# Attention's weighted values: 32x32 row-tiled products in place of zero-filled 128x128 products

### What is the reference?

```python
ar = jnp.einsum('bhnd,bhmd->bhnm', qr, kr) + jnp.einsum('bhnd,bhmd->bhnm', qi, ki)
ai = jnp.einsum('bhnd,bhmd->bhnm', qi, kr) - jnp.einsum('bhnd,bhmd->bhnm', qr, ki)
mag = jnp.sqrt(ar ** 2 + ai ** 2 + 1e-08) * HD ** (-0.5)
w = jax.nn.softmax(mag, axis=-1)                  # (b, 8, 4, 4)
out_r = jnp.einsum('bhnm,bhmd->bhnd', w, vr)      # the weighted values
out_i = jnp.einsum('bhnm,bhmd->bhnd', w, vi)
attn_r = out_r @ Wo_r.T + bo_r
attn_i = out_i @ Wo_i.T + bo_i
```

### Which lines change?

The weighted values of each 32x32 block become a product of its own: 32 rows of V (32 x 128 as weights) and 32 columns of `spread`. The four row tiles r write to four different banks, and four heads share these four banks, 128 columns each. `spread` holds the blocks alone, so it is no longer cleared, and the transposes take all 128 partitions at once: 2 a chunk in place of 8. There is one signal for four heads in place of one for each. The copy and the subtraction read a head from four banks, in pieces of 32 columns. ScalarE waits before each copy until VectorE has done all subtractions but the last one asked for. The output projection's first product waits for 8 subtractions (4 before), and the scores for all 16.

```diff
--- before.py
+++ after.py
@@ -912,13 +912,21 @@
         total = m.sb("total", [P, H * G])
         weight = m.sb("weight", [P, H * G, N])
         apart = m.sb("apart", [P, H * G, 32])
-        spread = m.sb("spread", [P, H * G, P])
+        spread = m.sb("spread", [P, H * G, 32])
         b_col = m.sb("b_col", [P, 2, DT])
-        banks = [m.bank(f"bank{i}") for i in range(8)]
-
-        def av_bank(h):
-
-            return banks[(h + 4) % 8]
+        psum = ctx.enter_context(nc.psum_tensor("attn_psum", [P, 8, 512], F32))
+        banks = [psum[:, i, :] for i in range(8)]
+
+        def av_banks(h):
+
+            first = 4 - h // 4 * 4
+            return psum[:, first:first + 4, P * (h % 4):P * (h % 4) + P]
+
+        def of_head(part, h):
+            return av_banks(h)[part].rearrange("p r (g x) -> p r g x", g=G)
+
+        def by_tile(o):
+            return o.rearrange("p (g r x) -> p r g x", g=G, r=4)
 
         b_landed, w_landed = m.sem("b_landed"), m.sem("w_landed")
         q_landed, v_landed = [m.sem(f"q_landed{i}") for i in range(2)], m.sem("v_landed")
@@ -926,7 +934,7 @@
         pair_done, masked_done, score_done = m.sem("pair_done"), m.sem("masked_done"), m.sem("score_done")
         step, mag_done, exp_done, apart_done = m.sem("step"), m.sem("mag_done"), m.sem("exp_done"), m.sem("apart_done")
         sum_done = m.sem("sum_done")
-        spread_done, cleared, negated, repeated = m.sem("spread_done"), m.sem("cleared"), m.sem("negated"), m.sem("repeated")
+        spread_done, negated, repeated = m.sem("spread_done"), m.sem("negated"), m.sem("repeated")
         av_done, o_hi_done, o_lo_done = m.sem("av_done"), m.sem("o_hi_done"), m.sem("o_lo_done")
         wo_done, out_done = m.sem("wo_done"), m.sem("out_done")
         stored = [m.sem(f"stored{i}") for i in range(2)]
@@ -953,7 +961,7 @@
                         sp.dma_start(q[part, half::2, :], rows(c, comp, half)).then_inc(q_landed[half], 16)
                         sp.dma_start(kk[part, half::2, 0, :], rows(c, 2 + comp, half)).then_inc(q_landed[half], 16)
                 if waits:
-                    sp.wait_ge(av_done, c * 8)
+                    sp.wait_ge(av_done, c * 2)
                 for comp in range(2):
                     sp.dma_start(v[:, :, :, comp, :].rearrange("p g h d -> p (g h) d"),
                                  qkv_in[bass.ds(c, 1), 4 + comp].rearrange("a p g (h d) -> p (a g h) d", h=H)).then_inc(v_landed, 16)
@@ -975,7 +983,6 @@
         def _(pool):
 
             nc.gpsimd.memset(mask[:], 0.0).then_inc(mask_done, 1)
-            nc.gpsimd.memset(spread[:], 0.0).then_inc(cleared, 1)
             pool.wait_ge(mask_done, 1)
             for n in range(P // TS):
                 if n:
@@ -997,10 +1004,12 @@
 
             def values(c):
                 for h in range(H):
-                    act.wait_ge(av_done, c * 8 + (h + 1))
+                    act.wait_ge(av_done, c * 2 + (h // 4 + 1))
                     for comp in range(2):
                         part, to = slice(64 * comp, 64 * comp + 64), slice(64 * (h % 2), 64 * (h % 2) + 64)
-                        nc.scalar.activation(o_hi[to, comp, h // 2, :], av_bank(h)[part, :], ACT.Copy).then_inc(o_hi_done, 1)
+                        if h:
+                            act.wait_ge(o_lo_done, c * 16 + (2 * h + comp - 1))
+                        nc.scalar.activation(by_tile(o_hi[to, comp, h // 2, :]), of_head(part, h), ACT.Copy).then_inc(o_hi_done, 1)
 
             def outputs(c):
                 for comp in range(2):
@@ -1055,7 +1064,6 @@
         @block.vector
         def _(dve):
             dve.wait_ge(mask_done, 1 + P // TS)
-            dve.wait_ge(cleared, 1)
 
             def scores(c):
                 for i, (h, _) in enumerate(HEADS):
@@ -1098,17 +1106,15 @@
                 for hh in range(2):
                     half = slice(H * G // 2 * hh, H * G // 2 * (hh + 1))
                     dve.wait_ge(apart_done, c * 2 + (hh + 1))
-                    for of in range(4):
-                        part = slice(32 * of, 32 * of + 32)
-                        nc.vector.transpose(spread[part, half, part], apart[part, half, :]).then_inc(spread_done, 1)
+                    nc.vector.transpose(spread[:, half, :], apart[:, half, :]).then_inc(spread_done, 1)
 
             def values(c):
                 for h in range(H):
                     for comp in range(2):
                         dve.wait_ge(o_hi_done, c * 16 + (2 * h + comp + 1))
                         part, to = slice(64 * comp, 64 * comp + 64), slice(64 * (h % 2), 64 * (h % 2) + 64)
-                        nc.vector.tensor_tensor(o_lo[to, comp, h // 2, :], av_bank(h)[part, :],
-                                                o_hi[to, comp, h // 2, :].bitcast(F32), ALU.subtract).then_inc(o_lo_done, 1)
+                        nc.vector.tensor_tensor(by_tile(o_lo[to, comp, h // 2, :]), of_head(part, h),
+                                                by_tile(o_hi[to, comp, h // 2, :].bitcast(F32)), ALU.subtract).then_inc(o_lo_done, 1)
 
             def repeat(c):
 
@@ -1151,7 +1157,7 @@
                     pe.wait_ge(negated, c * 4 + (i + 1))
                     pe.wait_ge(repeated, c * 4 + (i + 1))
                     if type(c) is not int or c:
-                        pe.wait_ge(o_lo_done, c * 16 + (2 * i - 6))
+                        pe.wait_ge(o_lo_done, c * 16)
                     for k, h in enumerate(heads):
                         for g in range(G):
                             for of in range(4):
@@ -1169,23 +1175,24 @@
                 if type(c) is not int or c:
                     pe.wait_ge(out_done, c * 8 + 4)
                 for hh in range(2):
-                    pe.wait_ge(spread_done, c * 8 + (4 * hh + 4))
+                    pe.wait_ge(spread_done, c * 2 + (hh + 1))
                     if hh and (type(c) is not int or c):
                         pe.wait_ge(out_done, c * 8 + 8)
-                    for g in range(G):
-                        for j in range(4):
-                            h = 4 * hh + j
-                            mm = nc.tensor.matmul(av_bank(h)[:, P * g:P * g + P], v[:, g, h, :, :].rearrange("p w d -> p (w d)"),
-                                                  spread[:, G * h + g, :], start=True, stop=True)
-                            if g == G - 1:
-                                mm.then_inc(av_done, 1)
+                    for j in range(4):
+                        h = 4 * hh + j
+                        for g in range(G):
+                            for r in range(4):
+                                rows = slice(32 * r, 32 * r + 32)
+                                mm = nc.tensor.matmul(av_banks(h)[:, r, 32 * g:32 * g + 32], v[rows, g, h, :, :].rearrange("p w d -> p (w d)"),
+                                                      spread[rows, G * h + g, :], start=True, stop=True)
+                    mm.then_inc(av_done, 1)
 
             def output(c, comp, k, f):
 
                 if not comp and (not k or not f):
 
 
-                    pe.wait_ge(o_lo_done, c * 16 + max(4 * k + 4, 2 * f + 2))
+                    pe.wait_ge(o_lo_done, c * 16 + max(4 * k + 4, 8))
                 s = slice(P * f, P * f + P)
                 mm = product(nc, banks[4 - 4 * comp + f][:], (w_hi[:, comp, k, s], w_lo[:, comp, k, s]),
                              (o_hi[:, comp, k, :], o_lo[:, comp, k, :]), k == 0, k == DT - 1)
```

### What did one profiled run look like?

How to read it: one execution, slowest core, us unless ns; L and a number is a source line. 1 busy time by engine, 2 the same in 40 slices (tenths; PEclk the granted TensorE clock), 3 DMA queues, 4 the chain that set the end, 5 groups by cost and what they waited for, 6 DMA issues and landing times. The chain is left out here.

```text
span 2937.7 us, 36288 instructions
## 1 busy us (share of the span) xinstructions
PE 2702.4 (92%) x13688; PEld 2203.8 (75%) x13688; DVE 1718.7 (59%) x2235; ACT 1166.7 (40%) x1697; POOL 292.9 (10%) x261
## 2 busy tenths in 40 slices
PE   7999899999999899979999998599978998969788
PEld 6888688888888688858888887477766777757666
DVE  5478765754497767542223222577644999987254
ACT  3434464234344553222111111355445656553354
POOL 1220212111210212000000000000004000013000
PEclk9999999999999999989999999799998999988899
DMA  8884759796965689553333233988834111132421
GB/s 294 201 229 165 179 156 253 258 284 161 232 211 145 154 221 245 193 189 153 123 129 129 120 123 131 204 223 210 200 113 155 53 50 57 50 116 99 161 104 40
DMA packets 199070, 478.49 MB, mean 163 GB/s; under 512 B 20082, under 2 KB 87666, under 8 KB 185908
## 3 DMA queue, kind: packets, MB, share of 16 engines
q1 hardware_dynamic: 170336, 359.27, 37.7%
q0 software_dynamic: 22576, 77.94, 14.2%
q10 hardware_dynamic: 6052, 39.85, 3.4%
HBM read 355.37 MB, written 90.18 MB: 152 GB/s over the span
## 5 line engine op out<-in xcount | busy, mean ns | idle before, releaser
L51 PE MATMUL enc_acc<-enc_b_hi,enc_w_hi 128*128 128x512 f32 x1792 | 702.7, 392 | 40.7 <-DVE enc_block L592 24.7
L52 PE MATMUL enc_acc<-enc_b_lo,enc_w_hi 128*128 128x512 f32 x1792 | 699.6, 390 | 0.0
L53 PE MATMUL enc_acc<-enc_b_hi,enc_w_lo 128*128 128x512 f32 x1792 | 699.6, 390 | 0.0
L574 DVE TENSOR_TENSOR enc_w_lo<-enc_w_raw,enc_w_hi 128x1024 fp32r<-128x1024 f32 x224 | 295.6, 1320 | 390.7 <-ACT enc_w_hi L454 390.6
L454 ACT ACTIVATE enc_w_hi<-enc_w_raw 128x1024 fp32r<-128x1024 f32 x224 | 236.7, 1058 | 603.7 <-PE enc_acc L53 481.9
L51 PEld LDWEIGHTS enc_acc<-enc_b_hi,enc_w_hi 128*128 128x128 f32 x1792 | 338.1, 189 | 114.0 <-issue 38.1
L52 PEld LDWEIGHTS enc_acc<-enc_b_lo,enc_w_hi 128*128 128x128 f32 x1792 | 338.1, 189 | 71.1 <-issue 1.0
L53 PEld LDWEIGHTS enc_acc<-enc_b_hi,enc_w_lo 128*128 128x128 f32 x1792 | 337.7, 188 | 70.5
L51 PE MATMUL proj_acc<-proj_s_hi,proj_w_hi 128*128 128x512 f32 x512 | 200.3, 391 | 20.3 <-DVE proj_s_lo L826 20.1
L849 DVE TENSOR_SCALAR proj_stage_d<-proj_acc,proj_b_col 128x512 f32<-128x512 f32 x64 | 43.6, 744 | 289.0 <-PE proj_acc L53 289.0
L52 PE MATMUL proj_acc<-proj_s_lo,proj_w_hi 128*128 128x512 f32 x512 | 200.0, 391 | 0.0
(11 more groups left out here) (195 smaller groups left out, 4541.3 us busy)
## 6 DMA issues: line engine op xcount, KB each, us to landing
enc_w_raw<-in_w_enc SPq DMA_DIRECT2D x296, 512.0 KB, 4.9
enc_w_raw<-in_w_enc POOLq DMA_DIRECT2D x88, 512.0 KB, 7.7
qkv<-proj_stage_d SPq DMA_DIRECT2D x32, 1024.0 KB, 3.9
enc_block<-enc_block POOLq DMA_DIRECT2D x60, 512.0 KB, 12.4
proj_s_raw<-s SPq DMA_DIRECT2D x18, 1024.0 KB, 7.9
sup_a_lo<-attn SPq DMA_DIRECT2D x68, 256.0 KB, 3.2
s<-enc_block SPq DMA_DIRECT2D x64, 256.0 KB, 5.9
qkv<-proj_stage_a ACTq DMA_DIRECT2D x16, 1024.0 KB, 3.9
```

The source lines that it names most:

```text
L51: nc.tensor.matmul(out, ah, bh, start=first, stop=False)
L52: nc.tensor.matmul(out, ah, bl, start=False, stop=False)
L53: return nc.tensor.matmul(out, al, bh, start=False, stop=last)
L574: nc.vector.tensor_tensor(w_lo[:, n % WS], in_slot(raw_index(g, p, i)), w_hi[:, n % WS].bitcast(F32), ALU.subtract).then_inc(w_lo_done, 1)
```

### How long did it take before?

| | us |
|---|---|
| median of 3 runs | 2937.42 (2933.4 to 2938.31) |
| profiled execution | 2939.51 |
| its span | 2937.7 |
| PE busy | 2702.4 (92%) |
| DVE busy | 1718.7 (59%) |
| ACT busy | 1166.7 (40%) |
| attention stage | about 1847 to 2197 of the span |

### What did the forecast say?

In attention, TensorE's scores-to-values run, then the ScalarE and VectorE splits, were taken to set each chunk's pace. 8 chunks at about 0.3 us plus 3 us gave +5 us, 2943 us, range 2930 to 2975.

### Faster or slower?

The kernel now needs 0.63% more time.

The changed kernel takes 2955.4 us against 2937.86 us before: +17.5 us, a ratio of 1.0063 with a 95% interval of 1.005 to 1.0076. The profiled executions are 2955.78 and 2939.51 us, with spans of 2954.0 and 2937.7 us.

What follows compares the result with a forecast made beforehand.

Steps and rivals of the forecast that it cites:

- the signals: Attention: splits led by one, handshakes perhaps 0.3 us a chunk; outputs waiting for eight splits cost 3 us in the last chunk.
- the products' form: Weighted values in attention: all gain from 256 row-tiled pairs hidden; the later or earlier first half shifts splits -0.4 to +0.5 us.
- The duration of the values: Weighted values on TensorE: 256 instruction pairs would take 3.6 to 7 us a chunk, if four row tiles load side by side.
- the pace: Row-tiled values on TensorE: pace taken from score products, every 27 ns behind the gap and every 14 ns at full clock.
- The feared serial weight loads: Values on TensorE: row tiles loading one after another would make them 21 us and the total over 3000 us.
- Hidden in the loop: Attention loop: splits on ScalarE and VectorE set the next scores' start, so the values' gain is hidden; only their first half counts.
- the handshakes between ScalarE and VectorE: Splits in attention: ScalarE leading VectorE by one split only adds perhaps 0.3 us a chunk.
- The chunk's length: Steady attention loop: a chunk takes about 37 us.
- The last chunk: End of attention: the outputs' wait for eight splits instead of four costs 3 us there.
- The transposes: Attention: they shrink from 5.84 us by about 4.4 us, with nothing on the path because TensorE starts before their end.

### Why the prediction's direction was right and its sum was not

The forecast was a small loss, 2943 us (+5), with a range up to 2975 us. The time, 2955.4 us, lies in the range, but half of the loss came from a cause that the forecast did not have. With that cause taken out the kernel took 2946.3 us, 3 us from the forecast, and that nearness is luck in part: the signals, forecast at about 5 us, cost 2.7, and the products' form, forecast at nothing, cost 6.2.

**Main cause, missed: where VectorE's superposition loop lies in its program.** The forecast took stages outside attention as fixed. They became 9.1 us longer. The change removes 18 VectorE instructions ahead of the superposition loop, and after that VectorE stands still for 5.1 and 5.0 us at the loop's two turns, with no releaser, while a queue fetches 50 packets of instructions in place of 39. With 18 one-column memsets put back the changed kernel took 2946.3 us, with 40 packets and no gap. With 110 such memsets (128 less 18) in the kernel before, nothing else changed, it took 2946.5 us in place of 2937.5, with 50 packets and the same two gaps. Over all traces, the stretch from the superposition's start to the end was 724.6 to 728.1 us in the three kernels without the gaps and 736.0 and 736.4 us in the two with them. So that the place of the loop costs the 9 us is shown. That each gap is the refetch of the loop's first instructions is inferred, but closely: three packets of that queue lie around each gap (2414 to 2421 us and 2518 to 2525 us), and the kernels without gaps have none there. The Trainium skill, "Runtime: NRT & Kernel Launch", section "Instruction fetch mechanics", says that a taken branch to a target outside the two pages held stalls until the target is fetched; gaps at the loop's turn that come and go with 10 or 11 packets agree with it.

**The duration of the values, mis-sized.** The forecast had 3.6 to 7 us for the 256 row-tiled instruction pairs of a chunk (a pair is a weight load and its product); they took 10.02 us, against 7.30 us for the 64 wide ones. Two steps of the forecast failed here. First, the pace: at full clock a pair took 28 ns (155 in the first 4.28 us), just past the slow end of the 14 to 27 ns assumed from the score products, which load 32 columns and not 128. Alone this would have made 7.2 us, no more than the wide products took. Second, the clock, of which the forecast expected no change in the values: TensorE's granted clock fell to 1.2 GHz in the middle of them, though TensorE had not idled, and the remaining 101 pairs went at 53 ns each. So against the kernel before the 2.7 us more are the clock's. The first outputs suffered too: after the one of 0.80 us the next eight products took 0.63 us each in place of 0.39.

**The feared serial weight loads did not come.** The forecast kept a tail above 3000 us in case row tiles load one after another. By tile (ns min/median/max) the loads take 200 ns each, yet pairs follow at 28 ns, so they overlap:

```profile
L1186 PEld LDWEIGHTS attn_psum<-attn_spread,attn_v x2048: 181/200/334, 1871.1 to 2175.5; 32*128 32x128 f32 x187
```

A load of 32 rows takes about as long as one of 128 rows (minimum 181 against 187 ns, median 200 against 192), as the Trainium skill's "TensorE: Matmul & The Clock Gate", section "LDWEIGHTS (loading the stationary operand)", has it: columns count, not rows. Four pairs at 28 ns make 112 ns, about the 114 ns that one wide fp32 pair took. Cutting the zeros out of a product saved TensorE nothing.

**Hidden in the loop: right in the main.** The forecast said that within the loop the splits on ScalarE and VectorE set when the next scores start, so the values' own time hardly counts. From chunk 1 to chunk 7 the changed kernel lost 0.9 us in all, although each chunk's values took 2.7 us more. The idle gap before the scores (2.96 us) took up most of it, and the scores after it ran at full clock, 1.33 us for 80 instructions in place of 2.15. With the old products and only the coarser signals, though, the same stretch took 244.2 us, 2.7 us less than the 246.9 us of the changed kernel, and two traces of the same attention code differ by 1.0 us. So the slower values were not quite free in the loop: some 0.4 us a chunk of the 2.7. The 0.3 us a chunk that the forecast gave to the handshakes between ScalarE and VectorE can't be seen: eight subtractions took 5.72 us, where 16 had taken 11.49. The chunk's length was misread: it is 40.8 us, not 37; the sum didn't use it.

**The last chunk: right in kind, too small.** Nothing follows it to hide behind. The forecast gave it 3 us; it cost 5.4. With the coarser signals alone it cost 3.8 us. The other 1.6 us lie for the most part in its outputs: from the first output product to the last it took 24.5 us, against 23.2 with the signals alone and 22.1 before, and 6.0 us of it were at half clock, against 3.2 and none. Over the whole kernel the signals alone cost 2.7 us (ratio 1.0009, 1.0 to 1.0019).

**The transposes: wrong for chunk 0.** The forecast saw nothing of their saving on the path. In the loop that holds. In chunk 0 TensorE waits for them, and its values started 2.2 us sooner. The next stretch, with chunk 0's values at half clock (14.43 us against 9.18), was then 1.5 us longer.

So the loss is 9.1 us placement, 2.7 signals, and 6.2 the row-tiled products with their banks and transposes, by differences between medians. Before rounding they add up to 17.9 us, counted from the 2937.46 us of the kernel before in 22 runs; the 17.5 counts from the 2937.86 us of its first four. Each of the three is known to about 3 us, as single times of one kernel lie up to 16 us apart. That the 6.2 us come from the clock is read from the traces: at the same signals the clock over the loop is 0.96 with wide products and 0.87 with row-tiled ones, at full clock four row-tiled pairs take what one wide pair takes, and the wide transposes save time. No run changed the clock alone, and why dense row-tiled products lower it stays open. The 1.6 us ahead of attention, in stages that are the same instructions, are open as well; the kernel before with 110 memsets added had 1.9 us there, and attention in it made them up.

### What carries over to other kernels?

Count what a change does to each engine's instruction count ahead of later loops; if a stage that wasn't touched gets slower, look for gaps without a releaser at the loop's turn and for the number of instruction packets, and test it by padding an idle stretch before judging the change itself. Take the pace of small tiled products from products of the same number of weight columns, not from ones with narrower weights, and ask what a dense run of them does to the clock. Coarser signals cost nothing inside this loop, which has slack; they cost 3.8 us in the last chunk, where the pipeline drains.

### What did the hardware show that was not expected?

- VectorE stood still for 4.8 to 5.1 us at each of the two turns of a loop of three passes, with 50 packets of instructions on one queue and three of them around each gap; with the loop 18 instructions further on in the program it did not, with 39 or 40.
- 256 pairs of 32x128 loads and 32-column products went at 28 ns a pair at 2.4 GHz, so that four of them took as long as one pair of a 128x128 load and a 128-column product (112 and 114 ns). After 4.3 us of them without idle time the granted clock fell to 1.2 GHz, where 64 of the wide pairs, zeros included, left it at 2.4 GHz.
- In the loop the half-clock stretch moved from the scores to the values and outputs and grew from 3.4 to 10.2 us a chunk, and the period of a chunk rose by no more than 0.3 us (40.8 us before, 40.9 to 41.1 after).
